# Query stage of a perceiver layer rewritten group by group, with attention's first operands split beside it

### Which function is being tuned?

```python
x = x + _L0_xattn_ref(_layernorm(x, axis=-1), ctx_2048, L0_xattn_Wq, L0_xattn_Wk, L0_xattn_Wv, L0_xattn_Wo, ...)
...
q = (hidden_states @ Wq).reshape(B, S, N_HEADS, HEAD_DIM)
k = (encoder_hidden_states @ Wk).reshape(B, S_enc, N_KV_HEADS, HEAD_DIM)
v = (encoder_hidden_states @ Wv).reshape(B, S_enc, N_KV_HEADS, HEAD_DIM)
q = rms_norm(q, q_norm_w)
k = rms_norm(k, k_norm_w)
...
scores = jnp.einsum('bqhd,bkhd->bhqk', q, k) * scale
```

### What was edited?

Tokens are normalized, turned and split one group at a time, the later groups between the heads of the group before; Wq is loaded and split in four parts of four heads. The squares stay whole: VectorE sums blocks of 32 columns with a transpose, and one fp32 matmul a group with a folding matrix adds the four partition blocks. ScalarE makes both the squares and the scaled queries. GpSimd splits Wk, Wv and the first context in the query stage, and the buffers are handed to attention on chip, as are the inverse norms; those of the last group are made in attention's first batch. The wait for the query stores moves to attention's SP. Loops over groups are unrolled.

```diff
+            load_x(0)
+            load_w(0)
+            sp.dma_start(norm_w[:, 0:1], d["q_norm_w"].rearrange("(p a) -> p a", a=1)).then_inc(norm_w_loaded, 16)
+            sp.dma_start(norm_w[:, 1:2], d["k_norm_w"].rearrange("(p a) -> p a", a=1)).then_inc(norm_w_loaded, 16)
+            load_w(1)
+            load_x(1)
+            load_w(2)
+            load_w(3)
+            for g in range(2, NG):
+                load_x(g)
+            for n, name in enumerate(("Wk", "Wv")):
+                sp.dma_start(kv_raw[:, n], d[name].rearrange("(c p) e -> p c e", p=P)).then_inc(kv_loaded, 16)
+            sp.dma_start(c_raw[:], d["ctxT"][0].rearrange("c p k -> p c k")).then_inc(c_loaded, 16)
...
-                group(g)
-            sp.wait_ge(rq_ready, NG)
-            sp.dma_start(d["rq"], rq[:].rearrange("p b j -> p (b j)")).then_inc(rq_stored, 16)
-            for stored in qw_stored:
-                sp.wait_ge(stored, 8 * NG * BAT)
-            sp.wait_ge(rq_stored, 16)
...
+            def inverse_norms(g):
+                pool.wait_ge(msq_ready, (g + 1) * Q32)
+                rows = slice(g * GB, (g + 1) * GB)
+                pool.tensor_tensor(rq[:, rows], msq[:, rows], neg_half[:].rearrange("p (b j) -> p b j", j=PAIRS),
+                                   ALU.pow).then_inc(rq_ready, 1)
...
+            deviation(1)
+            pool.wait_ge(kv_loaded, 32)
+            for n, (hi, lo) in enumerate(((d["wk_hi"], d["wk_lo"]), (d["wv_hi"], d["wv_lo"]))):
+                pool.tensor_copy(hi[:], kv_raw[:, n]).then_inc(kv_step, 1)
+                pool.wait_ge(kv_step, 2 * n + 1)
+                pool.tensor_tensor(lo[:], kv_raw[:, n], hi[:], ALU.subtract).then_inc(kv_step, 1)
+            for g in range(NG - 1):
+                if g + 2 < NG:
+                    deviation(g + 2)
+                inverse_norms(g)
+                if g == 0:
+                    pool.wait_ge(c_loaded, 16)
+                    for n, (a, z) in enumerate(PIECES):
+                        pool.tensor_copy(c_hi[:, :, a:z], c_raw[:, :, a:z]).then_inc(c_step, 1)
+                        pool.wait_ge(c_step, 2 * n + 1)
+                        pool.tensor_tensor(c_lo[:, :, a:z], c_raw[:, :, a:z], c_hi[:, :, a:z], ALU.subtract
+                                           ).then_inc(c_step, 1)
...
+            def weights_lo(k):
+                dve.wait_ge(w_hi_ready, k + 1)
+                dve.tensor_tensor(w_lo[:, :, heads(k)], w_raw[:, :, heads(k)], w_hi[:, :, heads(k)], ALU.subtract
+                                  ).then_inc(w_lo_ready, 1)
+            def rows_lo(g, c):
+                dve.wait_ge(hi_ready, g * C + c + 1)
+                dve.tensor_tensor(xT_lo[:, c, g * GT:(g + 1) * GT], tp[c][:], xT_hi[:, c, g * GT:(g + 1) * GT],
+                                  ALU.subtract).then_inc(lo_ready, 1)
+            def mean_squares(g):
+                dve.wait_ge(folded, g + 1)
+                for i in range(2):
+                    for k in range(2):
+                        rows = slice((2 * i + k) * 32, (2 * i + k) * 32 + 32)
+                        dve.tensor_scalar(
+                            msq[rows, g * GB:(g + 1) * GB].rearrange("p b j -> p j b"),
+                            fold_ps[rows].rearrange("p (j i b k) -> p j i b k", i=2, b=GB, k=2)[:, :, i, :, k],
+                            1.0 / P, RMS_EPS, ALU.mult, ALU.add).then_inc(msq_ready, 1)
...
+            statistics(0)
+            normalize(0)
+            weights_lo(0)
+            for c in range(C):
+                rows_lo(0, c)
...
+            for g in range(NG):
                 for h in range(NH):
...
+                    n = g * NH + h
+                    dve.wait_ge(sq_ready, n + 1)
+                    if h == 0 and g >= 2:
+                        dve.wait_ge(folded, g - 1)
+                    dve.tensor_reduce(part[:, g % 2, h], sq[:, n % 2].rearrange("p (i e) -> p i e", e=32), AX_X,
+                                      ALU.add, apply_transpose=True).then_inc(summed, 1)
+                    if g == 0 and h in LO_AT:
+                        weights_lo(LO_AT[h])
+                    if g > 0 and h == PICK_AT:
                         mean_squares(g - 1)
...
+                    if g + 1 < NG:
+                        if h == STATS_AT:
+                            statistics(g + 1)
+                        if h == ROWS_AT:
+                            normalize(g + 1)
+                        if h in TURN_AT:
+                            rows_lo(g + 1, TURN_AT[h])
...
+            def weights_hi(k):
+                act.wait_ge(w_loaded[k], 16)
+                act.activation(w_hi[:, :, heads(k)], w_raw[:, :, heads(k)], ACT.Copy).then_inc(w_hi_ready, 1)
...
+            act.wait_ge(wqk_ready, 1)
+            for g in range(NG):
                 for h in range(NH):
...
+                    n = g * NH + h
+                    k, i = h // HQ, h % HQ
+                    act.wait_ge(q_ready, n + 1)
+                    if n >= 2:
+                        act.wait_ge(summed, n - 1)
+                    act.activation(sq[:, n % 2], qp[n % RING][:], ACT.Square).then_inc(sq_ready, 1)
+                    if i == 0 and g * BAT + k >= 2:
+                        act.wait_ge(qw_stored[k % 2], (g * BAT + k) // 2 * 16)
+                    act.activation(qw[:, k % 2, :, i], qp[n % RING][:].rearrange("p (b s) -> p b s", s=S), ACT.Copy,
+                                   scale=wqk[:, 0:1]).then_inc(qw_ready, 1)
+                    if g == 0 and h in HI_AT:
+                        weights_hi(HI_AT[h])
+                    if g + 1 < NG and h in TURN_AT:
+                        rows_hi(g + 1, TURN_AT[h])
...
+            def turn(g, c):
                 pe.wait_ge(xn_ready, (g + 1) * TPG)
...
+                if g > 0:
+                    pe.wait_ge(lo_ready, (g - 1) * C + c + 1)
                 for t in range(TPG):
...
+                    last = pe.transpose(tp[c][:, t * P:(t + 1) * P], x[:, g * TPG + t, c * P:(c + 1) * P], ident[:])
+                last.then_inc(turned, 1)
+            def fold_sums(g):
+                pe.wait_ge(summed, (g + 1) * NH)
+                if g == 0:
+                    pe.wait_ge(consts, 4 + Q32)
+                else:
+                    pe.wait_ge(msq_ready, g * Q32)
+                pe.matmul(fold_ps[:], fold[:].rearrange("p r e -> p (r e)"),
+                          part[:, g % 2].rearrange("p h i -> p (h i)"), start=True, stop=True).then_inc(folded, 1)
+            for c in range(C):
+                turn(0, c)
+            for g in range(NG):
                 for h in range(NH):
...
+                    n = g * NH + h
+                    if h == 0:
+                        pe.wait_ge(lo_ready, (g + 1) * C)
+                    if g == 0 and h % HQ == 0:
+                        pe.wait_ge(w_lo_ready, h // HQ + 1)
+                    if n >= RING:
+                        pe.wait_ge(qw_ready, n - RING + 1)
+                    i = 0
                     for w, xs in ((w_hi, xT_hi), (w_hi, xT_lo), (w_lo, xT_hi)):
                         for c in range(C):
...
+                            last = pe.matmul(qp[n % RING][:], w[:, c, h * P:(h + 1) * P],
+                                             xs[:, c, g * GT:(g + 1) * GT], start=i == 0, stop=i == 3 * C - 1)
+                            i += 1
                     last.then_inc(q_ready, 1)
...
+                    if g > 0 and h == FOLD_AT:
+                        fold_sums(g - 1)
+                    if g + 1 < NG and h in TURN_AT:
+                        turn(g + 1, TURN_AT[h])
+            fold_sums(NG - 1)
...
+            for stored in d["qw_stored"]:
+                sp.wait_ge(stored, d["qw_stores"])
...
+                if first_step(b, h):
+                    for hh in range(KH):
+                        split_queries(0, hh)
+                if isinstance(b, int) and b == 0:
+                    query_norms(h)
...
+    with ExitStack() as ctx:
+        m = Memory(nc, ctx, "handed")
+        for name in ("c_hi", "c_lo"):
+            d[name] = m.sbuf(name, [P, C, padded], F32R)
+        d["c_raw"] = m.sbuf("c_raw", [P, C, padded])
+        for name in ("wk_hi", "wk_lo", "wv_hi", "wv_lo"):
+            d[name] = m.sbuf(name, [P, C, KH * P], F32R)
+        d["ident"] = m.sbuf("ident", [P, P])
+        d["fold"] = m.sbuf("fold", [P, P // 32, 32])
+        d["msq"] = m.sbuf("msq", [P, B, pairs])
+        d["rq"] = m.sbuf("rq", [P, B, pairs])
+        d["qw_stored"] = [m.sem(f"qw_stored{i}") for i in range(2)]
+        d["qw_stores"] = 16 * (T // 512) * (NH // 4) // 2
+        query_stage(nc, d)
+        attention_stage(nc, d)
```

More of the change, by code:

```diff
@@ L51, in sem, with key_pieces @@
         return self.ctx.enter_context(self.nc.semaphore(f"{self.stage}_{name}"))
+def key_pieces(padded):
+    piece = -(-padded // P)
+    return [(c * piece * 32, min((c + 1) * piece * 32, padded)) for c in range(P // 32)]
 def query_stage(nc, d):
@@ L68, in query_stage @@
```

(226 more changed lines are left out.)

78 lines of the change are left out of this document (18 added, 60 removed).

### What does the profiler show before the change?

The page is one execution under the profiler, slowest core; times in us unless marked ns, Lnnn a source line. Parts: engine busy times, 40 slices in busy tenths (PEclk is TensorE's granted clock), DMA queues, the critical chain, the costliest instruction groups (busy, mean ns, idle before and its releaser), DMA issues. The chain is left out here.

```text
span 3559.4 us, 81693 instructions
## 1 busy us (share of the span) xinstructions
PE 3244.8 (91%) x22418; PEld 3086.7 (87%) x22418; DVE 2507.0 (70%) x6837; ACT 2082.0 (58%) x4100; POOL 1408.8 (40%) x1078
## 2 busy tenths in 40 slices
PE   7779999999999999999999999999999995876464
PEld 5579999999999999999999999999999994765343
DVE  6657777777777777777777777777777773676311
ACT  5456666666666666666666666666666662221232
POOL 1344444444444444444444444444444422110585
PEclk9989999999999999999999999999999997987787
DMA  3322222222222222222222222222222217330688
GB/s 118 120 98 78 82 77 76 75 75 75 81 80 76 75 75 77 91 86 76 81 75 75 81 80 76 75 75 78 82 76 76 75 55 175 79 70 24 159 210 198
DMA packets 246108, 316.94 MB, mean 89 GB/s; under 512 B 96416, under 2 KB 197664, under 8 KB 245792
## 3 DMA queue, kind: packets, MB, share of 16 engines
q1 hardware_dynamic: 225056, 244.83, 21.8%
q10 hardware_dynamic: 8704, 52.50, 4.1%
q0 software_dynamic: 12288, 18.88, 2.8%
HBM read 263.72 MB, written 52.41 MB: 89 GB/s over the span
## 5 line engine op out<-in xcount | busy, mean ns | idle before, releaser
L657 POOL TENSOR_TENSOR attn_kT_lo<-attn_kT_raw,attn_kT_hi 128x416 fp32r<-128x416 f32 (+1 forms) x512 | 497.3, 971 | 932.4 <-DVE attn_kT_hi L791 932.4
L878 DVE TENSOR_TENSOR attn_pT<-attn_pT 128x512 fp32r<-128x512 f32 (+1 forms) x896 | 575.8, 643 | 124.9 <-ACT attn_pT L760 112.7
L1001 PE MATMUL attn_o_ps<-attn_pT,attn_v_hi 128*128 128x256 f32 (+1 forms) x3328 | 641.3, 284 | 7.7 <-DVE attn_pT L878 2.2
L863 DVE CUSTOM_DVE_ANT_0 attn_probs<-attn_s,attn_row_b 128x416 f32<-128x416 f32 (+1 forms) x1024 | 570.9, 567 | 57.3 <-PE attn_s L970 56.2
L718 ACT ACTIVATE attn_probs<-attn_probs,attn_shift,attn_rqb 128x801 f32<-128x801 f32 (+1 forms) x512 | 537.6, 1050 | 75.9 <-DVE attn_shift L904 75.9
L1001 PEld LDWEIGHTS attn_o_ps<-attn_pT,attn_v_hi 128*128 128x128 f32 (+1 forms) x3328 | 548.4, 188 | 34.1 <-DVE attn_pT L878 24.7
L760 ACT ACTIVATE attn_pT<-attn_pT 128x512 fp32r<-128x512 f32 (+1 forms) x896 | 500.5, 559 | 127.1 <-PE attn_pT L984 123.4
L827 DVE TENSOR_TENSOR attn_v_lo<-attn_v,attn_v_hi 128x512 fp32r<-128x512 f32 (+1 forms) x448 | 292.2, 652 | 376.1 <-ACT attn_v_hi L742 376.1
L984 PE MATMUL attn_pT<-attn_ident,attn_probs 128*128 128x128 f32 (+1 forms) x3328 | 512.9, 273 | 2.2 <-ACT attn_probs L718 0.6
L742 ACT ACTIVATE attn_v_hi<-attn_v 128x512 fp32r<-128x512 f32 (+1 forms) x448 | 254.4, 568 | 390.7 <-PE attn_v L948 329.0
L1001 PE MATMUL attn_o_ps<-attn_pT,attn_v_lo 128*128 128x256 f32 (+1 forms) x1664 | 464.6, 279 | 0.0
(11 more groups left out here) (204 smaller groups left out, 6320.9 us busy)
## 6 DMA issues: line engine op xcount, KB each, us to landing
attn_row_b<-scratch_rows SPq DMA_DIRECT2D x128, 544.0 KB, 3.8
attn_row_b<-scratch_rows SPq DMA_DIRECT2D x128, 416.0 KB, 3.6
attn_c_raw<-ctxT ACTq DMA_DIRECT2D x32, 1602.0 KB, 7.5
scratch_qT<-query_qw SPq DMA_DIRECT2D x16, 1024.0 KB, 4.4
attn_q_raw<-scratch_qT SPq DMA_DIRECT2D x32, 512.0 KB, 3.3
scratch_oT<-attn_oT SPq DMA_DIRECT2D x128, 128.0 KB, 1.8
rec_oT<-scratch_oT SPq DMA_DIRECT2D x32, 512.0 KB, 7.0
scratch_rows<-attn_factors_T SPq DMA_DIRECT2D x520, 1.9 KB, 1.3
```

The source lines that it names most:

```text
L657: pool.tensor_tensor(kT_lo[:, h % 2, a:z], kT_raw[:, g % 2, 0:z - a], kT_hi[:, h % 2, a:z], ALU.subtract).then_inc(kT_lo_ready, 1)
L863: dve.tensor_tensor_reduce(out=probs[:, h % 2, q, a:z], in0=s_bank(n)[:, 0:z - a], in1=krb[:, a:z], scale=1.0, scalar=LOWEST, op0=ALU.mult ...
L878: dve.tensor_tensor(pT[:rows, bank, 0:n, 1], pT_ps[bank][:rows, 0:n], pT[:rows, bank, 0:n, 0], ALU.subtract).then_inc(pT_lo_ready, 1)
L1001: last = pe.matmul(o_ps[:], v[:n, hh // 2, t, head], pT[:n, bank, i, low], start=t == 0 and n3 == 0, stop=t == NT - 1 and n3 == 2)
```

### What were the times without the change?

| | |
|---|---|
| median of 3 runs | 3560.67 us (3555.78 to 3566.29) |
| profiled execution | 3561.1 us, span 3559.4 us, mean granted clock 0.963 |
| PE / DVE / ACT / POOL busy | 91% / 70% / 58% / 40% of the span |
| transposed sum of 128x416 squares on DVE (attention, L798) | 602 ns, mean of 512 |
| pow on POOL, 128x64 (L182) | 10548 ns, mean of 4 |
| split of a context piece, 128x832, low part on POOL (L645) | 1984 ns, mean of the first 6 |

### Did it help?

Faster: a run takes 2.1% less time than it did.

The changed kernel took 3485.74 us (median of 4, 3482.60 to 3490.89), against 3561.85 us for the kernel before beside it: a ratio of 0.9787, 95% interval 0.9775 to 0.9799, or 76.1 us less.

What follows compares the result with a forecast made beforehand. TensorE was taken to bound the query loop and to wait before and behind it. Gains of 18 (start), 23 (loop), 27 (tail) and about 4 us (attention's first projections) sum to 72 us: 3,488 us, range 3,472 to 3,508.

Steps and rivals of the forecast that it cites:

- The start: Start of the query stage: with one group and a quarter of Wq ahead, first product near 12.5 us, 18 us gained.
- The two matmuls for the squares: Query loop: the two matmuls that sum squares leave TensorE, 0.45 us a head, 64 times, 29 us.
- ScalarE and VectorE: Query loop: ScalarE's two passes of about 0.6 us fit under 1.38 us a head, narrowly; VectorE's transposed sum, near 0.74, too.
- What comes back into the loop: Query loop: turning three groups, four folding matmuls and a short stall or two cost some 6 us, leaving 23 gained.
- The tail: Last head to attention's first product: work moves beside the loop, about 6 us remain, 27 us gained.
- Attention's first steps: Attention's first projections: no more waiting for one split piece after another, TensorE warm; about 4 us gained.
- The 128 attention steps should stay as they are: Attention: the 128 steps keep their time; GpSimd's leftover powers, 128x16 each, fit in its idle time.
- the slower case: Attention: moved buffers or later waits cost each of 128 steps 0.7 us, 90 in all, about 3,578 us; slower by over 0.3%: 0.02.

### Why the prediction held

The main cause of the measured 76 us is that the query stage reaches attention's first product at 118.7 us instead of 191.2, and three parts share in it. With the work for attention put back behind the loop (Wk, Wv and the first context, and the last group's power) the kernel lost 29.2 us, with the two matmuls for the squares put back on TensorE 27.7 us, and with all preparation put back ahead of the loop 20.3 us, each against a variant of the changed kernel that takes 3478.7 us, in which GpSimd's split of Wk and Wv is moved to a later group. The 20.3 us are too many for the start: with them the first product came at 38.2 us, in the kernel before at 31.1. The forecast was 3,488 us, the median 3,485.7. Point by point:

- The start. Said: first product near 12.5 us, 18 us gained. Measured: 12.73 us, 18.4 us gained. Right.
- The two matmuls for the squares, 0.45 us a head, 29 us. Measured: a head went from 1.83 to 1.36 us, and putting two such matmuls back cost 27.7 us. Right.
- ScalarE and VectorE were said to fit under TensorE's time a head. They do: 0.60 and 0.69 us on ScalarE, which waits 0.18 us for TensorE each head, and 0.71 us for the transposed sum, against an estimate of 0.74.
- What comes back into the loop: turns, folds and "a short stall or two", 6 us in all. The loop gained 24.6 us where 23 were forecast, but by two errors of opposite sign. One stall alone cost about 6.6 us: GpSimd's split of Wk and Wv held up VectorE's normalization of the second group (6.14 us for 1.38), and TensorE stood 5.4 us and came back at half pace. With that split moved elsewhere the normalization took 1.34 us, and the loop 95.8 us from first product to last square instead of 102.3. Against it, the prediction overlooked that TensorE in the old loop also waited 4.8 us in all for the mean squares of the group before. So this term was mis-sized on both sides. The group of the kernel before, over its first 260 us:

```profile
L312 PE MATMUL query_ssq<-query_sq_hi,query_select 128*16 128x512 f32 x64 | 25.2, 393 | 5.5 <-DVE query_mean_sq L226 4.8 <-DVE query_sq_lo L253 0.7
```

- The tail, 27 us from about 6 us left. Measured: 3.6 us left, 29.5 gained. The mechanism, work that lay in a row behind the loop now lies beside it, was shown by putting it back: TensorE then stood for 30.0 us.
- Attention's first steps, about 4 us, because the projections "no longer wait for one split piece after another, and TensorE comes to them warm". This step failed. In the 3.6 us before them TensorE did little more than one fold, and attention's first products ran at half pace. Stretches of the changed kernel (us, then busy us and count of PE, PEld, DVE, ACT, POOL, then granted clock, share of the DMA engines, GB/s):

```profile
100.00:115.00 15.00, 15.00 (x67) 12.11 (x65) 8.87 (x16) 12.98 (x22) 10.55 (x1) 1.00 0.62 210
115.00:118.60 3.60, 0.73 (x3) 0.30 (x2) 1.83 (x6) 1.18 (x2) 0.00 (x0) 1.00 0.40 135
118.60:122.00 3.40, 3.31 (x14) 3.33 (x15) 0.00 (x0) 0.39 (x1) 0.17 (x2) 0.52 0.56 189
```

  The same for the variant with the split of Wk and Wv moved:

```profile
112.00:116.00 4.00, 3.89 (x16) 3.87 (x17) 0.32 (x1) 0.60 (x1) 0.17 (x2) 0.50 0.62 193
116.00:120.00 4.00, 2.89 (x9) 2.29 (x8) 0.75 (x2) 0.93 (x2) 1.07 (x1) 0.50 0.21 81
```

  In the changed kernel the granted clock is 1.00 up to 118.6 us and 0.52 from there to 122.0, which is the lower level, 1.2 GHz, for nearly all of that stretch. The gain was 2.8 us. In the variant half pace lasted from 112 to 120 us, much as in the kernel before (0.50 from 191.2 to 200.2 us), and the gain was only 0.4 us; so the waits for split pieces were worth about that much. The other three variants fall into the same two kinds. From first product to first output it took 63.4 us with the two matmuls put back (0.52 for the first 3.4 us, then 1.00), and 65.7 and 65.9 us with the preparation or the work for attention put back (0.50 for the first 8 us). So what is gained there goes with the moment at which the clock returns. Why it returned sooner in two of the kernels is not shown.
- "The 128 attention steps should stay as they are", with GpSimd's leftover powers in its idle time. Nearly. From first to last attention output the kernel before took 2686.6 us, and the changed kernel and its four variants 2691.6 to 2691.9. Those 5 us are in every trace with the change, but there is one trace without it. About 0.9 us come between the first two outputs, where one leftover power did not fit: GpSimd has no idle time from 183.3 to 194.4 us, and TensorE waits for its split of the keys, which it did not in the kernel before. Rows of the changed kernel:

```profile
185.26 2.90 POOL L669 TENSOR_TENSOR handed_rq<-handed_msq,attn_neg_half 128x16 f32<-128x16 f32 x1
...
195.79 0.40 PE L959 MATMUL attn_s<-attn_kT_hi,attn_q_hi 128*128 128x354 f32 x1 [0.71 <-POOL attn_kT_lo L657]
```

  After that the lag grows by about 0.05 us a step to 6.6 us, and 1.5 us of it are made up in the last five steps; what causes this was not tried and stays open. All of it is far below the 0.7 us a step that the slower case needed.

So the sum came out within 3 us of the median partly by luck. In the loop, a stall that was too small in the forecast and waits that were missing from it cancelled. In the profiled executions 2.5 us more were gained in the tail than forecast, against 1.2 us less in attention's first steps and 5.0 us lost in the 128 steps, and the gain there was 70.3 us.

### What carries over to other kernels?

Read a stage's worth from three instants: first product, last product, first product of the next stage. Here they gave the gain to within a few microseconds although the stage is 5% of the program. When work is moved beside a loop, look not only at whether the engine has idle time but at which instructions of its neighbours run at that moment: GpSimd's splits of Wk and Wv were free beside the transposed sums (0.71 us each, as always) and matmuls and cost 6.6 us beside one normalization, and moving them by two groups took that back up to attention's first product. A gain that was promised "because TensorE is warm" should be read from the granted clock of the first stretch after the gap.

### What did the hardware show that was not expected?

In the changed kernel GpSimd held VectorE up for some pairs of instructions and not for others. A 128x256 normalization (both input and output on chip, two scalars a partition) took up to 2498 ns beside GpSimd's 128x1024 splits, where the median was 412 ns. A 128x4 addition of a constant took 0.62 us instead of 0.17 beside the context's split, and ended with it (at 75.03 and 75.01 us). But the same normalization took 1.35 us for four tiles while GpSimd was inside a 10.56 us power, and the statistics of four tiles took 1.36 us beside the context's split, as always. The Trainium skill, "SBUF — State Buffer", section "Who interferes with whom", says that VectorE in its mode with two ports contends with GpSimd and that "Whoever issues first gets the shared pair for the whole instruction". The long normalizations beside the splits agree with it; the normalization inside the power does not, since by that rule, if it runs in that mode as the long ones suggest, it would have had to wait for the power to end. Here the measurement decides: how long GpSimd shuts VectorE out depends on which instruction GpSimd runs. The power and the normalization inside it, from the timeline of the changed kernel:

```profile
53.27 10.56 POOL L197 TENSOR_TENSOR handed_rq<-handed_msq,query_neg_half 128x64 f32<-128x64 f32 x1 [1.50 <-DVE handed_msq L260]
...
53.86 1.35 DVE L241 TENSOR_SCALAR query_x<-query_x,query_mv,query_rstd 128x256 f32<-128x256 f32 x4
```
